# Layer 1's attention by keys: scores keys by queries, a separate pass for the maxima, and other places for the rotations and for the next keys and values

**Profile.** The page is one execution under the profiler, slowest core; times in us unless marked ns, Lnnn a source line. Parts: engine busy times, 40 slices in busy tenths (PEclk is TensorE's granted clock), DMA queues, the critical chain, the costliest instruction groups (busy, mean ns, idle before and its releaser), DMA issues.

```text
span 1847.4 us, 26157 instructions
## 1 busy us (share of the span) xinstructions
PE 1547.3 (84%) x8946; PEld 560.5 (30%) x8946; DVE 1302.3 (70%) x2230; ACT 1120.6 (61%) x1479; POOL 435.4 (24%) x410
## 2 busy tenths in 40 slices
PE   3788699999999999999799965999947469978944
PEld 2412233333333332333223322443324312312213
DVE  4698777778877787877598977666632277677774
ACT  4687576767867678777476752555523456656532
POOL 6302242334433344333000032444400000000000
PEclk7957899999999999999899977999978858977977
DMA  4000000000000000000200000111000000000000
GB/s 118 7 1 6 1 1 1 1 1 7 1 1 1 2 2 1 1 1 2 56 1 1 1 19 26 43 43 43 21 0 1 1 0 1 1 1 1 1 1 23
DMA packets 11868, 20.27 MB, mean 11 GB/s; under 512 B 1558, under 2 KB 11046, under 8 KB 11558
## 3 DMA queue, kind: packets, MB, share of 16 engines
q1 hardware_dynamic: 11750, 18.76, 3.8%
HBM read 18.23 MB, written 0.52 MB: 10 GB/s over the span
## 4 chain that ended last, share of the span: by engine, by line
PE 51%; DVE 17%; issue 16%; ACT 8%; POOL 4%; DMA 2%; ACTq 0%; SPq 0%; POOLq 0%; DVEq 0%
PE PS L1676 20%; PE PS L1661 12%; POOL WRK L559 4%; DVE KNB L1037 4%; PE PS L1708 3%; PE PS L1624 3%; DVE WRK L1087 3%; ACT KNB L724 2%; ACT WRK L704 2%; PE PS L1551 2%; PE PS L1934 1%; DMA KNB<-in_ctx_fm_dram 1%; DVE QS L1093 1%; DVE KB L967 1%; ACT KB L625 1%
## 5 line engine op out<-in xcount | busy, mean ns | idle before, releaser
L1087 DVE TENSOR_TENSOR WRK<-WRK 128x768 f32<-128x768 f32 (+1 forms) x500 | 545.0, 1090 | 51.4 <-ACT WRK L704 39.2
L704 ACT ACTIVATE WRK<-PS 128x1024 f32<-128x1024 f32 (+1 forms) x510 | 496.9, 1022 | 115.1 <-PE PS L1661 102.0
L1676 PE MATMUL PS<-WRK,V 128*64 128x512 f32 (+1 forms) x2040 | 497.8, 608 | 0.0
L1037 DVE CUSTOM_DVE_ANT_0 KNB<-PS,KNB 128x512 f16<-128x512 f32 (+2 forms) x464 | 331.2, 731 | 117.5 <-PE PS L1708 105.4
L536 POOL TENSOR_TENSOR WRK<-WRK 128x256 f32<-128x256 f32 x300 | 269.8, 899 | 424.5 <-ACT WRK L704 404.3
L724 ACT ACTIVATE KNB<-PS 128x512 f16<-128x512 f32 (+2 forms) x306 | 181.2, 592 | 120.0 <-PE PS L1708 119.6
L1812 PE MATMUL PS<-WRK,KNB 128*128 128x512 f16 x828 | 199.1, 387 | 28.7 <-DVE KNB L967 10.9
L1661 PE MATMUL PS<-Q,KB 64*128 64x512 f16 (+1 forms) x1428 | 192.1, 381 | 12.0 <-ACT WRK L704 11.9
L1676 PEld LDWEIGHTS PS<-WRK,V 128*64 128x64 f32 (+1 forms) x2040 | 124.5, 136 | 246.7 <-issue 177.2
L1661 PE MATMUL PS<-KNB,KB 64*128 64x512 f16 (+1 forms) x1224 | 152.4, 377 | 0.0
L559 POOL TENSOR_TENSOR WRK<-KB,WRK 128x1024 f16<-128x1024 f32 x46 | 98.4, 2139 | 136.1 <-ACT WRK L797 136.1
(11 more groups left out here) (324 smaller groups left out, 1605.4 us busy)
## 6 DMA issues: line engine op xcount, KB each, us to landing
V<-in_moe_w_dram SPq DMA_DIRECT2D x44, 192.0 KB, 2.4
KNB<-in_ctx_fm_dram SPq DMA_DIRECT2D x1, 2401.5 KB, 17.5
CTX<-in_ctx_fm_dram SPq DMA_DIRECT2D x1, 2401.5 KB, 13.7
BW<-in_bit_w_dram SPq DMA_DIRECT2D x1, 960.0 KB, 7.4
PWK<-in_pair_w_dram SPq DMA_DIRECT2D x4, 192.0 KB, 2.6
SM<-in_small_dram SPq DMA_DIRECT2D x1, 716.5 KB, 4.4
XT<-in_x_fm_dram SPq DMA_DIRECT2D x1, 512.0 KB, 5.4
X<-in_x_tm_dram SPq DMA_DIRECT2D x1, 512.0 KB, 7.3
```

Source lines behind the costliest of these rows:

```text
L704: e.activation(PR[0:r, u % 2, b, :], bank(2 * b, 2 * b + 2, slice(0, r)), ACT.Exp).then_inc(S("exp"), 1)
L1037: return e.tensor_tensor_reduce(diffs, sums, diffs, 0.5, NEG, ALU.add, ALU.max, accum_out=out)
L1087: e.tensor_tensor(total, total, part, ALU.add).then_inc(S("acc"), 1)
L1676: ins = e.matmul(PS[h * HD:(h + 1) * HD, 4, :], v(r, j, h), PR[0:r, unit_no(hf, i) % 2, b, h * HALF:(h + 1) * HALF], start=(j == 0), stop= ...
```

**Starting point.**

| | before |
|---|---|
| median of 3 runs | 1853.2 us |
| the profiled execution | 1849.08 us |
| its span, first to last instruction | 1847.4 us |
| TensorE matmul busy | 1547.3 us (84%) |
| VectorE busy | 1302.3 us (70%) |
| ScalarE busy | 1120.6 us (61%) |
| GpSimd busy | 435.4 us (24%) |
| mean granted TensorE clock | 0.895 |

**Task.**

```python
def _L1_attn_ref(Q, rot_w, scale, bias):
    q = givens_rotate(rot_w[0], Q)          # 2x2 rotations of neighbouring columns
    k = givens_rotate(rot_w[1], Q)
    v = givens_rotate(rot_w[2], Q)
    ...
    cin = jnp.einsum('bhqd,bhkd->bhqk', q * sgn, k)
    attn = jax.nn.softmax((2.0 + 2.0 * cin) / scale + bias, axis=-1)
    ave = jnp.einsum('bhqk,bhkd->bhqd', attn, v)
    inner = jnp.sum(ave * ave * sgn, axis=-1, keepdims=True)
    denom = jnp.sqrt(jnp.clip(jnp.abs(inner), 1e-08, None))
    out = (ave / denom)[:, 0]
    return out[..., 1:]

def _L1_xattn_ref(...):
    ...
    for Wa, ba in ((W_att0, b_att0), (W_att1, b_att1)):
        kv = bitnet_linear(image_embeds, Wa, ba)
        k = jnp.concatenate([kv, kv], axis=-1)
        scores = jnp.einsum('bse,bpe->bsp', fused, k) * inv_sqrt_e
        attn = jax.nn.softmax(scores, axis=-1)
        fused = fused + 0.1 * jnp.einsum('bsp,bpe->bse', attn, k)
```

**Patch.**

- Layer 1's attention has two passes. The first makes scores queries by keys from bf16 copies of queries and keys, and VectorE takes only the maxima. The maxima are written into diagonal matrices, once for all tiles.
- The second pass makes scores keys by queries in fp32, on top of a product of ones and the diagonals that puts the shift into PSUM. ScalarE takes exponentials, and they go straight into the product with the values. VectorE adds the exponentials up, and 8 products with ones give the denominators. There is no turning over and no copy of it.
- Value pieces of round 0 are made beside the first pass, key pieces beside the second, in banks 6 and 7 in turn; a piece waits for the one two before it. Value pieces no longer get the bias: it is added to the attention's output.
- The 14 sums and differences of round 0 are made during the experts' start, between expert blocks 0 and 1. Those of round 1 go through bank 5 beside the units of round 0's attention.
- The rotation matrices are made after layer norm 2.

```diff
-SCH = [(c, min(KW, NH - c)) for c in range(0, NH, KW)]
+SCW = 460
+SCH = [(c, min(SCW, NH - c)) for c in range(0, NH, SCW)]
 NSC = len(SCH)
-NVT = -(-KT // 16)
-NEXT_KV = ([("dk", c) for c in range(NKC)] + [x for c in range(NSC) for x in (("kd", c), ("ks", c))]
-           + [("values", i) for i in range(NVT)])
+NVT = -(-KT // 8)
+SIDES = [(c, side) for c in range(NSC) for side in range(2)]
+NEXT_KV = [("values", i) for i in range(NVT)] + [("dk", c) for c in range(NKP)]
+def kv_bank(x):
+    return 6 + NEXT_KV.index(x) % 2
 def kv_freed(r, x):
     if x[0] == "dk":
-        return "lk_lo", r * NKC + x[1] + 1
-    if x[0] == "kd":
-        return "lk16", r * 2 * NSC + 2 * x[1] + 1
-    if x[0] == "ks":
-        return "lk16", r * 2 * NSC + 2 * x[1] + 2
-    return "v2", r * NVT + x[1] + 1
+        return "lk_lo", r * NKP + x[1] + 1
+    return "vt_ev", r * NVT + x[1] + 1
...
-        SWAP = HB_[:, 0:D]
-        ROT = HB_[:, D:4 * D].rearrange("p (a d) -> p a d", a=3)
-        G3 = HB_[:, 512:518].rearrange("p (a b) -> p a b", b=2)
-        GQ = HB_[:, 520:526].rearrange("p (a b) -> p a b", b=2)
-        GN = HB_[:, 528:531]
-        GD = HB_[:, 532:535]
-        GR = HB_[:, 536:539]
-        HS = HB_[:, 540:544]
+        RT = sb("RT", [P, 4 * D + 40])
...
@@ -353,8 +355,11 @@
         HQ = W_[2]
         HK = W_[3]
         HV = QS[:, :].rearrange("p (j d) -> p j d", j=NT)
-        HP = [W_[0], W_[1]]
-        HPT = [W_[4 + i].rearrange("p (j d) -> p j d", j=NT) for i in range(2)]
+        HP = [W_[0], W_[1], W_[4]]
+        HACC = W_[5]
+        HQ16, HK16 = [Q1[:, h * T:(h + 1) * T].bitcast(BF16) for h in range(2)]
+        HDIAG = DIAG[:, 0, :, :].bitcast(BF16)
+        ones_b = sb("ones_b", [P, P], BF16)
         HO = KF[1][:, 0:T].rearrange("p (j d) -> p j d", j=NT)
...
@@ -545,6 +551,15 @@
             for i in range(1, 3):
                 e.wait_ge(S("ax"), i + 1)
                 e.partition_all_reduce(AM[:, i:i + 1], AX[:, i:i + 1], P, RED.max).then_inc(S("am"), 1)
+            link(e.memset(SWAP, 0.0))
+            w3 = SWAP.rearrange("p (a b) -> p a b", b=2)
+            diag(w3[:, :, 1], 0, 1.0, [[-2, D // 2]])
+            diag(w3[:, :, 0], -1, -1.0, [[-2, D // 2]])
+            e.sem_inc(S("swap"), 1)
+            link(e.memset(DUP, 0.0))
+            for base in (0, HD, -HD):
+                diag(DUP, base)
...
                         beside((CHAIN, chain), s, SLOTS)
             copy_out(2 * PAIRS - 1)
             ln(2)
+            e.wait_ge(S("rot_n"), 1)
+            e.activation(GD, GN, ACT.Sqrt).then_inc(S("rot_sd"), 1)
...
+                b = kv_bank(x)
+                if x[0] == "dk":
+                    a, w = KP[x[1]]
+                    first = LAG if x[1] == 0 else 0
+                    e.wait_ge(S("lk_ps"), r * NKP + x[1] + 1)
+                    if first:
+                        e.activation(LKH[r][:, 0:LAG], PS[:, b, 0:LAG], ACT.Identity, scale=scale, bias=sm(f"b_att{r}"))
+                    e.activation(LKH[r][:, a + first:a + w], PS[:, b, first:w], ACT.Copy,
+                                 scale=scale).then_inc(S("lk_hi"), 1)
+                else:
+                    i = x[1]
+                    full = min(8, KT - 1 - 8 * i)
+                    e.wait_ge(S("vt_ps"), r * NVT + i + 1)
+                    ins = e.activation(V2[r][:, 8 * i:8 * i + full, :], PS[:, b, 0:full * HD].rearrange(
+                        "p (a b) -> p a b", b=HD), ACT.Copy, scale=scale)
+                    if full < 8:
+                        ins = e.activation(V2[r][0:TAIL, KT - 1, :], PS[0:TAIL, b, full * HD:(full + 1) * HD],
+                                           ACT.Copy, scale=scale[0:TAIL, :])
+                    ins.then_inc(S("vt_ev"), 1)
+            def sums_and_differences(r, c, side, b):
+                a, w = SCH[c]
+                scale = WS[:, 2 + 4 * r:3 + 4 * r]
+                e.wait_ge(S("lk16_ps"), r * 2 * NSC + 2 * c + side + 1)
+                if side:
+                    e.wait_ge(S("bit_q"), 1)
+                    e.activation(LK16[r][:, NH + a:NH + a + w], PS[:, b, 0:w], ACT.Identity, scale=scale,
+                                 bias=B2[:, r:r + 1]).then_inc(S("lk16"), 1)
+                else:
+                    e.activation(LK16[r][:, a:a + w], PS[:, b, 0:w], ACT.Copy, scale=scale).then_inc(S("lk16"), 1)
             def silu(n, slot):
@@ -807,6 +848,8 @@
...
             e.activation(BIG[:, ROUT:ROUT + NT * E], bank(4), ACT.Sigmoid).then_inc(S("sig"), 1)
             silu(0, 0)
+            for n, (c, side) in enumerate(SIDES):
+                sums_and_differences(0, c, side, 6 + n % 2)
             e.wait_ge(S("rw_t"), 1)
...
-            e.wait_ge(S("rot_n"), 1)
-            e.activation(GD, GN, ACT.Sqrt).then_inc(S("rot_sd"), 1)
             e.wait_ge(S("hq"), 1)
-            e.activation(HQ, bank(0, 2), ACT.Copy, scale=HS[:, 0:1])
-            e.activation(HK, bank(2, 4), ACT.Copy)
-            e.activation(HV.rearrange("p j d -> p (j d)"), bank(4, 6), ACT.Copy).then_inc(S("hqkv"), 1)
-            def h_exp(t):
-                b = 2 * (t % 2)
-                e.wait_ge(S("h_max"), t + 1)
-                if t >= 2:
-                    e.wait_ge(S("h_pt"), t - 1)
-                e.activation(HP[t % 2], bank(b, b + 2), ACT.Exp, bias=HNM[:, t:t + 1],
-                             accum_out=HL[:, t:t + 1]).then_inc(S("h_exp"), 1)
-            h_exp(0)
-            for t in range(NT):
-                e.wait_ge(S("h_pt"), t + 1)
-                if t >= 2:
-                    e.wait_ge(S("h_av"), t - 1)
-                e.activation(HPT[t % 2].rearrange("p j d -> p (j d)"), bank(4, 6),
-                             ACT.Copy).then_inc(S("h_ptc"), 1)
-                if t + 1 < NT:
-                    h_exp(t + 1)
-                beside((NEXT_KV, kv(0, 4)), t, NT)
+            e.activation(HQ, bank(0, 2), ACT.Copy, scale=HS[:, 0:1]).then_inc(S("h_in"), 1)
+            e.activation(HK, bank(2, 4), ACT.Copy).then_inc(S("h_in"), 1)
+            e.activation(HV.rearrange("p j d -> p (j d)"), bank(4, 6), ACT.Copy).then_inc(S("h_in"), 1)
+            for i in range(NVT):
+                kv(0, ("values", i))
+            for j in range(NT):
+                b = 2 * (j % 2)
+                e.wait_ge(S("h_st"), j + 1)
+                if j >= len(HP):
+                    e.wait_ge(S("h_av"), j - len(HP) + 1)
+                    e.wait_ge(S("h_acc"), j - len(HP) + 1)
+                e.activation(HP[j % len(HP)], bank(b, b + 2), ACT.Exp).then_inc(S("h_exp"), 1)
+                beside((NEXT_KV[NVT:], lambda x: kv(0, x)), j, NT)
             for t in range(NT):
                 e.wait_ge(S("h_o"), 1)
                 ins = e.activation(HSQ[:, t, :], HO[:, t, :], ACT.Square, accum_out=HI[:, t:t + 1])
@@ -906,7 +898,9 @@
...
-                        beside((NEXT_KV, kv(1, 6)), i, NU)
+                        beside((NEXT_KV, lambda x: kv(1, x)), i, NU)
+                        if i < len(SIDES):
+                            sums_and_differences(1, *SIDES[i], 5)
                 copy_out(hf)
...
                     if p + 1 == PAIRS:
                         beside((CHAIN, chain), s, SLOTS)
+                    if p + 1 == PAIRS and s == SLOTS - 3:
+                        g = sm("rot").rearrange("p (a b) -> p a b", b=2)
+                        link(e.tensor_tensor(GQ, g, g, ALU.mult))
+                        e.tensor_reduce(GN, GQ, X, ALU.add).then_inc(S("rot_n"), 1)
                 if p + 1 < PAIRS:
...
+            e.wait_ge(S("rot_sd"), 1)
+            e.wait_ge(S("swap"), 1)
+            link(e.reciprocal(GR, GD))
+            link(e.tensor_tensor(G3, sm("rot").rearrange("p (a b) -> p a b", b=2),
+                                 GR.unsqueeze(2).to_broadcast([P, 3, 2]), ALU.mult))
+            for a in range(3):
+                link(e.tensor_scalar(ROT[:, a, :], ident[:, :], G3[:, a, 0:1], None, ALU.mult))
+                link(e.scalar_tensor_tensor(ROT[:, a, :], SWAP, G3[:, a, 1:2], ROT[:, a, :], ALU.mult, ALU.add))
+            sbv = sm("sb")
+            link(e.reciprocal(HS[:, 1:2], sbv[:, 0:1]))
+            link(e.tensor_scalar(HS[:, 0:1], HS[:, 1:2], 2.0, None, ALU.mult))
+            e.tensor_tensor(HS[:, 2:3], HS[:, 0:1], sbv[:, 1:2], ALU.add).then_inc(S("rot"), 1)
+            e.wait_ge(S("rot"), 1)
...
+                b = kv_bank(x)
+                scale = WS[:, 2 + 4 * r:3 + 4 * r]
+                first = LAG if x[1] == 0 else 0
+                e.wait_ge(S("lk_hi"), r * NKP + x[1] + 1)
+                if first:
+                    link(e.tensor_scalar(TMPB, PS[:, b, 0:LAG], scale, sm(f"b_att{r}"), ALU.mult, ALU.add))
+                    split_lo(LKL[r][:, 0:LAG], TMPB, LKH[r][:, 0:LAG])
+                e.scalar_tensor_tensor(LKL[r][:, a + first:a + w], PS[:, b, first:w], scale,
+                                       LKH[r][:, a + first:a + w], ALU.mult, ALU.subtract).then_inc(S("lk_lo"), 1)
+            e.wait_ge(S("h_in"), 1)
```

(191 more changed lines are left out.)

34 lines of the change are left out of this document (removed).

**Effect.** New time over old: 0.9755, so faster.

The kernel after takes 1805.37 us, the median of four runs (1802.95 to 1806.99), against 1852.57 us for the kernel before in the same comparison (1844.26 to 1855.24). The ratio is 0.9755 with a 95% interval of 0.9732 to 0.9777: faster by 47 us, or about 2.5%. The profiled execution of after took 1806.99 us, its span is 1805.3 us, and the mean granted TensorE clock is 0.903.

The account below looks back on a forecast made before the run. Layer 1's attention was taken as bound by latency, with TensorE also behind one pair of banks; its terms summed to about 70 us instead of 111.8, a gain of 42, giving likeliest 1811 us, range 1801 to 1823.

Parts of the forecast that it names:

- TensorE never waits in the second pass: Layer 1's attention, second pass: TensorE should never wait, at 4.9 us per key tile, 39 us for eight.
- The rival: Second pass stays at clock 0.5, 39 us become 78; with other losses about 1866 us; slower given 0.03.
- The second pass: 39 us and 3 more for the clock: Layer 1's attention: eight key tiles at 4.9 us, 39 in all, plus some 3 us until the clock has risen.
- The first pass, for the maxima: about 12 us: Layer 1's attention: bound by VectorE's maxima, 8 x 1.3 us, plus the first tile, about 12 us at low clock.
- Shifts and diagonals: 2 us: Layer 1's attention, between first and second pass: shifts and diagonals take 2 us.
- Projections 7.6, evictions and bf16 copy 3.5: Start of layer 1's attention: projections 7.6 us as before, then three evictions and the bf16 copy, about 3.5 us.
- Tail 2.5: End of layer 1's attention: last exponential, denominators and reciprocal take 2.5 us.
- The rotations move to where VectorE waits anyway: Rotations leave the start of layer 1's attention for a VectorE wait; projections start at once, 7.6 us as before.
- Nothing is lost at the experts' start by the 14 sums and differences: Experts' start: about 11 us of ScalarE and TensorE work fits where both idle over half of 37 us; no loss.
- Round 0 of the cross-attention stays within 2 us: Beside round 0's attention TensorE does the same work in smaller pieces; time stays within 2 us.

**Why the prediction was right, and which terms were mis-sized.**

The forecast was 1811 us (1801 to 1823); measured were 1805.4. It held that the attention of layer 1 was bound by a chain of latencies and by TensorE standing behind the single pair of banks of the next keys and values, and that the stage from the copied input to the normalized output would fall from 111.8 us to about 70. It fell to 63.7 in the profile, and that stage is the whole gain: 48.1 us, against 47.2 between the medians. The gain forecast was 42 us, 6 less than the stage gave. That the two profiled spans differ by just 42.1 is luck: the stage gave more than forecast, and the rest of that pair, of which the forecast expected no loss at the experts' start and at most 2 us in round 0 of the cross-attention, lost 6.

**The main cause** is how the next keys and values are made, in pieces beside the attention's tiles. Before, each of 19 pieces went through one pair of banks, and TensorE stood until it had been taken out, 2.5 us for a key piece with its two evictions and 1.2 for a sum or difference with one, before it could go on. After, round 0's value and key pieces are half as wide, use two banks in turn and wait two behind, and the sums and differences are made at the experts' start. With the new form of the attention and round 0's old pieces the kernel took 1842.1 us, against 1805.4: the pieces are worth 36.7 us there. With the old form of the attention and everything else new it took 1816.1: the form is worth 10.7, some of which may come from that kernel's scores having one pair of banks instead of two. The rest of the change in the stage is the rotations, which had held the projections up for 3.3 us. With these taken off, the stage's 48.1 us are 34 to 36 for the pieces and 9 to 11 for the form. What round 1's new pieces do to the total was not run alone; round 0 of the cross-attention, beside which they are made, took 101.7 and 101.3 us. Within the pieces, the one-behind wait through one bank, put back alone, cost 8.6 us, and the 14 sums and differences, put back alone beside the second pass, cost 18.0. What is left lies in what these two do together, in the width, and in the value pieces, which moved beside the first pass and lost their bias on VectorE; these were not taken apart.

Point by point:

- *TensorE never waits in the second pass.* Right: 40.15 us busy of 40.5. The rival, that the pass would stay at the low clock, did not come: the granted clock there was 0.96 on average (the full level is 1.00, 2.4 GHz). Beside the maxima, where TensorE was busy for 6.85 of 11.3 us, it had been 0.85.
- *The second pass: 39 us and 3 more for the clock.* Too long: 38.7 us from first seed to last value product. The value products took 1.78 us a tile, not the 2.05 read from before, where they followed a wait; here they follow scores directly. The clock was up after the first key tile (its seeds, the shifts put into PSUM, and its scores took 1.12 and 2.95 us, the next ones 0.43 and 1.72), so about 2 us were lost, not 3.
- *The first pass, for the maxima: about 12 us.* It took 9.8 us. The eight maxima ran back to back, 9.4 us in all or 1.17 each, not 1.3, the first tile's scores stood only 0.4 us ahead of them, and the evictions and matmuls of the value pieces fitted between. *Shifts and diagonals: 2 us*; they took 1.4.
- *Projections 7.6, evictions and bf16 copy 3.5.* 8.5 and 3.3: more of the fp32 projections ran at the low clock (queries and keys took 6.65 us, not the 5.77 of before). *Tail 2.5*: 2.0. All terms: 8.5 + 3.3 + 9.8 + 1.4 + 38.7 + 2.0 = 63.7.
- *The rotations move to where VectorE waits anyway.* The projections do start at once (1360.15, right behind the input's copy at 1360.10), which took 3.3 us out of the stage. But VectorE did not merely wait in the gap that they were put into: GpSimd works there and held three of the rotations' six large operations, so the rotations took 17.7 us instead of 3.1 and the routing started 2.7 us later. With the rotations made later the routing had those 2.7 us back and the kernel took 1806.0 us, so nothing measurable hung on it.
- *Nothing is lost at the experts' start by the 14 sums and differences.* For these pieces it held: the experts took 253.4 us with them and 253.9 in each of the two kernels made without them there, and the slack took them in (ScalarE's busy time in 37 us rose from 7.6 to 16.6). But the experts had taken 250.9 us before, and take 253.0 to 253.9 in all five variants. What costs the 2 to 3 us is open.
- *Round 0 of the cross-attention stays within 2 us.* Right: 101.7 us before and 101.3 after.

The forecast named both causes but did not weigh them against each other. The trace of before gives a first weight: a tile whose only pieces were two sums or differences took 8.9 us, of which 3.1 were those pieces and the waits for them. But a tile of the old form without its pieces is not simply the rest, 5.8 us: with the new pieces beside it a tile took 7.1 us on average, up to 9.2, as some still waited for a key piece.

**What to carry to other kernels.**

Work put "beside" a chain is free only while nobody waits for its way out: count, for each piece, how many steps the engine in front can go on before it needs the buffer back, and compare that with the time of the evictions. One buffer and "one behind" left TensorE idle for 22 of 77 us in the new form's second pass, with all engines under 75% busy; two buffers helped until three or four pieces fell into one tile. When a change brings a new form of a computation and a new schedule at once, build the two mixed kernels before giving the form the credit, and list what else differs between them and the kernel before: here the rotations, 3.3 us.

**What the runs showed of the hardware.**

GpSimd can hold VectorE for whole instructions. After, the timeline of VectorE and of GpSimd at the experts' start:

```profile
1093.78 0.35 DVE L1282 SCALAR_TENSOR_TENSOR RT<-RT 128x128 f32<-128x128 f32 x1
1093.81 4.79 POOL L567 MEMSET KA<- 128x5632 f16 x1 [0.15 <-POOL V L564]
1094.16 4.52 DVE L1281 TENSOR_SCALAR RT<-ident,RT 128x128 f32<-128x128 f32 x1
...
1098.72 5.53 DVE L1282 SCALAR_TENSOR_TENSOR RT<-RT 128x128 f32<-128x128 f32 x1
1098.75 10.85 POOL L486 TENSOR_SCALAR_AFFINE_SELECT KA<-KA 128x5632 f16<-128x5632 f16 x2
...
1104.28 5.39 DVE L1281 TENSOR_SCALAR RT<-ident,RT 128x128 f32<-128x128 f32 x1
1109.71 0.35 DVE L1282 SCALAR_TENSOR_TENSOR RT<-RT 128x128 f32<-128x128 f32 x1
...
1110.68 1.23 DVE L961 TENSOR_TENSOR WRK<-XT,WRK 128x1024 f16<-128x1024 f32 x1
1111.82 1.02 DVE L961 TENSOR_TENSOR KNB<-V,KNB 128x384 f16<-128x384 f32 x2
```

`tensor_scalar` on 128x128 (L1281), which takes 0.29 us when GpSimd is idle, ends with GpSimd's memset at 1098.6 (4.52 us) or with its select at 1109.6 (5.39 us). `scalar_tensor_tensor` (L1282), which has two inputs in SBUF, takes 0.35 us beside the memset and 5.53 beside the select. The same shows before: the split of the input, a `tensor_tensor` with two inputs in SBUF, ran beside the memset in 1.22 us (1.23 with GpSimd idle), and two splits of the weights took 10.91 us beside the selects (1.02 with GpSimd idle):

```profile
1092.20 4.79 POOL L552 MEMSET KA<- 128x5632 f16 x1 [0.15 <-POOL V L549]
1097.15 10.98 POOL L481 TENSOR_SCALAR_AFFINE_SELECT KA<-KA 128x5632 f16<-128x5632 f16 x2 [0.16 <-POOL KA L552]
```

```profile
1095.52 1.22 DVE L967 TENSOR_TENSOR WRK<-XT,WRK 128x1024 f16<-128x1024 f32 x1 [4.28 <-ACT WRK L777]
1097.62 10.91 DVE L967 TENSOR_TENSOR KNB<-V,KNB 128x384 f16<-128x384 f32 x2 [0.87 <-ACT KNB L791]
```

The Trainium skill, page "SBUF — State Buffer", section "Who interferes with whom", says that VectorE and GpSimd share one pair of ports as an exclusive lock held for a whole instruction, that `tensor_scalar` can take it in its two-port modes, and that an operation with two SBUF inputs collides only with a GpSimd instruction that reads SBUF. The traces agree on each: the `tensor_scalar` was held by the memset (4.52 us), the operations with two inputs were not (0.35 and 1.22 us) but were by the select (5.53 us, and 10.91 for two).
